# A post-norm decoder on one core: two of four batches prepared ahead of the Mamba loop, the other two's projections of u, dt and gate inside it

**Trace summary.** The page is one execution under the profiler, slowest core; times in us unless marked ns, Lnnn a source line. Parts: engine busy times, 40 slices in busy tenths (PEclk is TensorE's granted clock), DMA queues, the critical chain, the costliest instruction groups (busy, mean ns, idle before and its releaser), DMA issues.

```text
span 1243.7 us, 13940 instructions
## 1 busy us (share of the span) xinstructions
PE 1040.7 (84%) x4166; PEld 640.2 (51%) x4166; DVE 791.6 (64%) x1823; ACT 614.2 (49%) x1580; POOL 437.4 (35%) x673
## 2 busy tenths in 40 slices
PE   8868696897788899876999899889998999898790
PEld 3334353454444347552565646565665656674680
DVE  6369999885788213788476756665665766525235
ACT  4496787871454320324666456555665466511340
POOL 0037585873034400023324243425132431135351
PEclk9969898989887999887999999999998999989895
DMA  6112222220890000100000000000000000003973
GB/s 243 38 42 70 66 86 65 89 83 9 324 279 15 1 1 1 31 1 1 1 1 1 1 0 1 1 1 1 1 1 1 1 1 1 1 1 127 289 246 101
DMA packets 36569, 69.05 MB, mean 56 GB/s; under 512 B 3688, under 2 KB 21100, under 8 KB 35728
## 3 DMA queue, kind: packets, MB, share of 16 engines
q1 hardware_dynamic: 34240, 63.96, 16.2%
q0 software_dynamic: 2256, 4.21, 0.9%
HBM read 58.69 MB, written 17.72 MB: 61 GB/s over the span
## 4 chain that ended last, share of the span: by engine, by line
PE 32%; DVE 20%; ACT 10%; POOL 7%; issue 6%; DMA 4%; SPq 0%; POOLq 0%; DVEq 0%; ACTq 0%
PE psum L684 5%; PE psum L794 4%; PE psum L893 4%; PE psum L870 4%; DMA rows_to<-arena 3%; PE psum L828 3%; DVE arena L1720 3%; PE psum L818 2%; ACT arena L1280 2%; PE psum L692 2%; ACT arena L1137 2%; DVE arena L1731 2%; PE psum L883 2%; DVE arena L1560 2%; POOL rows_of L2063 1%
## 5 line engine op out<-in xcount | busy, mean ns | idle before, releaser
L1985 POOL TENSOR_TENSOR arena<-arena 128x1024 f32<-128x1024 f32 x64 | 151.3, 2374 | 139.4 <-DVE arena L1521 134.0
L1720 DVE TENSOR_REDUCE arena<-psum 128x1 f32<-128x512 f32 x128 | 87.9, 686 | 96.6 <-PE psum L870 53.4
L2027 POOL TENSOR_TENSOR arena<-arena 128x512 f32<-128x512 f32 x48 | 52.8, 1099 | 261.7 <-DVE arena L1699 261.4
L549 PE MATMUL psum<-arena 128*128 128x512 f32 x256 | 129.1, 640 | 12.6 <-POOL arena L1985 6.6
L893 PE MATMUL psum<-arena 128*128 128x256 f32 x512 | 123.9, 384 | 5.6 <-ACT arena L1295 5.6
L870 PE MATMUL psum<-arena 128*128 128x512 f32 x256 | 123.0, 606 | 2.7 <-ACT arena L1254 2.7
L893 PEld LDWEIGHTS psum<-arena 128*128 128x128 f32 x512 | 97.6, 192 | 46.1 <-issue 27.3
L1521 DVE TENSOR_TENSOR_SCAN arena<-arena,psum 128x1024 f32<-128x1024 f32 x42 | 95.5, 2277 | 21.3 <-PE psum L577 9.3
L1295 ACT ACTIVATE arena<-psum 128x512 f32<-128x512 f32 x128 | 73.4, 596 | 58.1 <-PE psum L883 57.3
L1280 ACT ACTIVATE arena<-psum,arena 128x512 f32<-128x512 f32 x128 | 98.5, 781 | 5.6 <-DVE arena L1722 5.6
L883 PE MATMUL psum<-arena 128*128 128x128 f32 x512 | 76.4, 280 | 26.7 <-DVE arena L1731 23.7
(11 more groups left out here) (267 smaller groups left out, 2084.0 us busy)
## 6 DMA issues: line engine op xcount, KB each, us to landing
arena<-bc_rows SPq DMA_DIRECT2D x64, 256.0 KB, 3.2
arena<-experts_of SPq DMA_DIRECT2D x31, 384.0 KB, 4.1
experts_of<-in_moe SPq DMA_DIRECT2D x3, 2048.0 KB, 25.2
arena<-in_attn SPq DMA_DIRECT2D x1, 5408.0 KB, 23.7
rows_of<-arena SPq DMA_DIRECT2D x1, 3983.5 KB, 41.4
arena<-in_ffn SPq DMA_DIRECT2D x1, 3136.0 KB, 10.3
arena<-in_in SPq DMA_DIRECT2D x4, 512.0 KB, 5.1
arena<-in_ctx SPq DMA_DIRECT2D x1, 2048.0 KB, 14.7
```

The lines of the kernel that those rows point to most:

```text
L549: mm = pe.matmul(bank(4 + j), ident, HC[:, it % 3, j * HALF:(j + 1) * HALF], start=(st == 0), stop=(st == NS - 1))
L1720: step(dve.tensor_reduce(nmax[:, g % 4:g % 4 + 1], bank(2 * (h % 2) + m), AX.X, ALU.max, negate=True))
L1985: pool.tensor_tensor(HC[:, it % 3, :].rearrange("p (m t) -> p m t", m=2), H[:, it % 2, :].rearrange("p (m t) -> p m t", m=2), CB[:, it % 4 ...
```

**Old kernel.**

| what | value |
|---|---|
| median of 3 runs | 1247.54 us |
| the profiled execution | 1245.48 us |
| its span | 1243.7 us |
| TensorE / VectorE / ScalarE / GpSimd busy | 84% / 64% / 49% / 35% |
| first and last scan of the loop start at | 66.1 and 287.0 us |
| 64 scans, each | 2.29 us |
| granted TensorE clock, mean | 0.931 |

**Reference program.**

```python
proj = x @ W_in.T
xs, z = jnp.split(proj, 2, axis=-1)
xp = jnp.pad(xs, ((0, 0), (d_conv - 1, 0), (0, 0)))
conv = conv_b
for k in range(d_conv):
    conv = conv + xp[:, k:k + l, :] * conv_w[:, k]
u = silu(conv)
x_dbl = u @ W_x.T
dt_r = x_dbl[..., :dt_rank]
Bm = x_dbl[..., dt_rank:dt_rank + d_state]
Cm = x_dbl[..., dt_rank + d_state:]
dt = jax.nn.softplus(dt_r @ W_dt.T + b_dt)
A = -jnp.exp(A_log)
dA = jnp.exp(dt[..., None] * A)
dBu = dt[..., None] * Bm[:, :, None, :] * u[..., None]
...
h = dA_t * h + dBu_t                       # a scan over time, for each of 16 states
y = jnp.einsum('bds,bs->bd', h, C_t)
...
y = jnp.moveaxis(ys, 0, 1) + u * D
y = y * silu(z)
return y @ W_out.T
```

**Patch.** The preparation is now done for the first two batches (columns 0 to 511, HALF), with the second half's projection of x and its convolution still ahead of the loop. The Silu of the second half's u, its rank, B/C, dt and z projections are done inside the loop, through PSUM bank 7, at the places that `BESIDE` lists as (quarter, state); ScalarE copies each out one step later. The convolution's last tap and bias are now applied by ScalarE as it evicts x's projection. The gate's Silu is applied later, in two calls on what was copied out plain. The softplus of quarters 2 and 3 starts at (1, 5) and (2, 4) in place of (1, 2) and (2, 2). The load of x goes from the start to step 24, and some buffers move. Also changed and not shown: eight semaphores of the last layer's reload become two, and `YS` shares its place with `U`.

```diff
-DT_BANKS = (4, 6, 0, 4)
+DT_BANKS = (2, 3, 0, 2)
+Z_BANKS = (4, 5, 3, 1)
...
 def dve_terms(it):
     return it + 1 - act_terms(it)
+BESIDE = {(0, 6): ("rank",), (0, 8): ("bc",), (0, 10): ("ut", 1, 0), (0, 12): ("ut", 1, 1), (0, 14): ("bt", 1),
+          (1, 0): ("dt", 4), (1, 2): ("dt", 5), (1, 4): ("dt", 6), (1, 6): ("dt", 7), (1, 8): ("z", 4),
+          (1, 10): ("ut", 2, 0), (1, 12): ("ut", 2, 1), (1, 14): ("z", 5), (2, 0): ("z", 6), (2, 2): ("z", 7),
+          (2, 10): ("ut", 3, 0), (2, 12): ("ut", 3, 1)}
+PLACE = {what: n for n, what in enumerate([("bt", 0), ("ut", 0, 0), ("ut", 0, 1)] + list(BESIDE.values()))}
...
-        SPZ = view((wa_start, NBLK * T)).rearrange("p (m t) -> p m t", m=NBLK)
+        SPZ = [view((at, T)).rearrange("p (m t) -> p m t", m=2)
+               for at in (X_[0], X_[0] + T, TTTW_[0], TTTW_[0] + T)]
...
             for it in range(STEPS):
+                if it == 24:
+                    sp.wait_ge(S["side_copied"], PLACE["bc",] + 1)
+                    sp.dma_start(bc_rows[:, HALF:], BCF[0:2 * NS, HALF:]).then_inc(S["bc_out"], 16)
+                    sp.wait_ge(S["dt_ready"], 2)
+                    sp.dma_start(arena[:, X_[0]:X_[0] + X_[1]], dram["x"]).then_inc(ld["x"], 16)
+                    sp.wait_ge(S["bc_out"], 32)
...
+                def project_z(b, n, m):
+                    for k in range(KD):
+                        mm = pe.matmul(bank(b), w_inT[:, k, DI + m * P:DI + (m + 1) * P], XT[:, k, n * HALF:(n + 1) * HALF],
+                                       start=(k == 0), stop=(k == KD - 1))
+                    return mm
+                def rank(m):
+                    pe.wait_ge(S["u_ready"], m + 1)
+                    return project_u(0, 0, RANK, 0, m)
...
+                pe.wait_ge(ld["in"], 32)
+                for m in range(NBLK):
+                    project_x(0, m)
+                pe.wait_ge(ld["in_x1"], 16)
+                project_x(1, 0)
                 pe.wait_ge(ld["mamba"], 16)
...
+                pe.wait_ge(S["xs_copied"], 4)
+                rank(0)
+                rank(1)
+                project_x(1, 1)
+                rank(2)
+                rank(3).then_inc(S["dbl_ps"], 1)
+                project_u(1, RANK, 2 * NS, 0, 0)
                 pe.wait_ge(S["dtr_copied"], 1)
...
+                for m in range(2):
+                    project_dt(DT_BANKS[m], 0, m).then_inc(S["dt_ps"], 1)
+                project_x(1, 2)
+                for m in range(1, NBLK):
+                    mm = project_u(1, RANK, 2 * NS, 0, m)
+                mm.then_inc(S["dbl_ps"], 1)
+                project_x(1, 3)
+                project_dt(DT_BANKS[2], 0, 2).then_inc(S["dt_ps"], 1)
                 pe.wait_ge(S["spz_ready"], 1)
-                project_dt(3)
-                pe.wait_ge(S["spz_ready"], NBLK)
+                project_dt(DT_BANKS[3], 0, 3).then_inc(S["dt_ps"], 1)
+                pe.wait_ge(ld["in_z"], 16)
+                pe.wait_ge(S["xs_copied"], 6)
+                pe.wait_ge(S["spz_ready"], 2)
+                pe.wait_ge(S["bc_ready"], 2)
+                for m in range(NBLK):
+                    project_z(Z_BANKS[m], 0, m).then_inc(S["z_ps"], 1)
...
+                def beside(what):
+                    pe.wait_ge(S["side_copied"], PLACE[what])
+                    if what[0] == "bt":
+                        if what[1] == 0:
+                            pe.wait_ge(S["bc_copied"], 1)
+                        for t in range(4):
+                            at = what[1] * HALF + t * P
+                            mm = pe.transpose(psum[:, 7, t * 2 * NS:(t + 1) * 2 * NS], BCF[0:2 * NS, at:at + P],
+                                              ident[0:2 * NS, 0:2 * NS])
+                    elif what[0] == "ut":
+                        k, r = what[1:]
+                        n, q = k // 2, k % 2
+                        pe.wait_ge(S["dt_ready"], k + 1)
+                        for t in range(2):
+                            for j in range(2):
+                                at = n * HALF + (2 * r + t) * P
+                                mm = pe.transpose(psum[:, 7, (2 * t + j) * P:(2 * t + j + 1) * P],
+                                                  DTU[:, 2 * q + j, at:at + P], ident)
+                    elif what[0] == "rank":
+                        pe.wait_ge(S["u_ready"], NBLK + 1)
+                        for m in range(NBLK):
+                            mm = project_u(7, 0, RANK, 1, m)
+                    elif what[0] == "bc":
+                        for m in range(NBLK):
+                            mm = project_u(7, RANK, 2 * NS, 1, m)
+                    elif what[0] == "dt":
+                        mm = project_dt(7, 1, what[1] - NBLK)
+                    else:
+                        mm = project_z(7, 1, what[1] - NBLK)
+                    mm.then_inc(S["side_ps"], 1)
...
+                pe.wait_ge(S["xs_copied"], 8)
                 spread_b(0)
-                turn_dtu(0, 0)
-                turn_dtu(0, 1)
+                beside(("bt", 0))
+                beside(("ut", 0, 0))
+                beside(("ut", 0, 1))
+                pe.wait_ge(S["spz_ready"], 4)
+                pe.wait_ge(S["z_copied"], NBLK)
                 for it in range(STEPS):
-                    k, st = it // NS, it % NS
+                    at = divmod(it, NS)
                     if it + 1 < STEPS and not on_act(it + 1):
                         spread_b(it + 1)
                     if on_act(it):
                         turn_term(it)
-                    if st in (8, 9) and k + 1 < 4:
-                        turn_dtu(k + 1, st - 8)
+                    if at in BESIDE:
+                        beside(BESIDE[at])
...
+                def take_x(n, m):
+                    g = 4 * n + m
                     act.wait_ge(S["proj_ps"], g + 1)
+                    if g == 0:
+                        act.wait_ge(ld["mamba"], 16)
+                    act.activation(U[:, m, n * HALF:(n + 1) * HALF], bank(g), ACT.Identity,
+                                   scale=conv_w[:, m, DCONV - 1:DCONV], bias=mb["conv_b"][:, m:m + 1])
                     act.activation(XS[:, m, 2 * n:2 * n + 2, DCONV - 1:], bank(g).rearrange("p (b t) -> p b t", b=2),
                                    ACT.Copy).then_inc(S["xs_copied"], 1)
-                def gate(g):
-                    m, n = g // 2 - 4, g % 2
-                    act.wait_ge(S["proj_ps"], g + 1)
-                    act.activation(ZS[:, m, n * 512:(n + 1) * 512], bank(g % 8), ACT.Silu).then_inc(S["z_ready"], 1)
                 def inner(m):
                     act.wait_ge(S["conv_done"], m + 1)
-                    act.activation(U[:, m, :], U[:, m, :], ACT.Silu).then_inc(S["u_ready"], 1)
+                    act.activation(U[:, m, 0:HALF], U[:, m, 0:HALF], ACT.Silu).then_inc(S["u_ready"], 1)
+                take_x(0, 0)
+                take_x(0, 1)
+                take_x(0, 2)
                 inner(0)
+                take_x(0, 3)
                 inner(1)
-                gate(8)
-                gate(9)
+                take_x(1, 0)
                 inner(2)
-                for g in range(10, 14):
-                    gate(g)
                 inner(3)
-                gate(14)
-                gate(15)
-                act.wait_ge(S["dbl_ps"], 2)
-                act.activation(DTR, bank(0, 2), ACT.Copy).then_inc(S["dtr_copied"], 1)
+                take_x(1, 1)
+                act.wait_ge(S["dbl_ps"], 1)
+                act.activation(DTR[:, 0:HALF], bank(0), ACT.Copy).then_inc(S["dtr_copied"], 1)
                 act.activation(a_neg, a_log, ACT.Exp).then_inc(S["a_exp"], 1)
...
+                take_dt(0)
+                take_dt(1)
+                act.wait_ge(S["spz_ready"], 2)
                 softplus_in(0)
...
+                take_x(1, 2)
+                softplus_log(0)
+                take_x(1, 3)
+                take_dt(2)
+                take_dt(3)
+                for m in range(NBLK):
+                    act.wait_ge(S["z_ps"], m + 1)
+                    act.activation(ZS[:, m, 0:HALF], bank(Z_BANKS[m]), ACT.Copy).then_inc(S["z_copied"], 1)
                 act.wait_ge(S["a_ready"], 1)
                 act.wait_ge(S["spz_ready"], NBLK)
+                act.wait_ge(S["z_copied"], NBLK)
+                beside(("bt", 0))
                 decay(0)
-                turned(0, 0)
-                turned(0, 1)
+                beside(("ut", 0, 0))
+                beside(("ut", 0, 1))
                 term(1)
                 for it in range(STEPS):
-                    k, st = it // NS, it % NS
+                    at = divmod(it, NS)
                     if it + 1 < STEPS:
                         decay(it + 1)
                     if it + 2 < STEPS and on_act(it + 2):
                         term(it + 2)
-                    if st == 2 and k + 1 < 4:
-                        softplus(k + 1)
-                    if st in (8, 9) and k + 1 < 4:
```

(131 more changed lines are left out.)

36 lines of the change are left out of this document (17 added, 19 removed).

**Outcome.** Slower: a run takes 0.71% more time than it did.

The changed kernel takes 1256.22 us (8 runs, 1254.36 to 1258.52) against 1246.16 us of before in the same comparison: ratio 1.0071, 95% interval 1.0053 to 1.0089. It is slower. A step of the loop is written (quarter, state). Where an engine sits idle for something it needs, the text says that it stands.

What follows compares the result with a forecast made beforehand. The loop was taken as close to bound by VectorE, busy 55.5 of 60 us. Terms -19 + 3 + 5.5 + 5 + 3 = -2.5 us gave 1245 us, less 1.5 for overlapping stalls: 1243.5 us, range 1230 to 1257.

Steps and rivals of the forecast that it cites:

- Gain ahead of the loop, 19 us: Preparation up to the first scan: work on the path halves, first scan at about 47 us instead of 66.1, gain 19 us.
- Split of the second half's B and C on VectorE, 3 us: In the loop, VectorE gets the second half's three parts, adding 3 us.
- Two Silus and a table load at (0, 2), 5.5 us of stand: ScalarE at (0, 2): two Silus of 2.0 us each and a 1.28 us table load add 5.5 us of stall.
- Late softpluses and the gate's second Silu, 5 us in all: ScalarE: 3.3 us more at (2, 4), and softpluses of quarters 2 and 3 no longer beside VectorE's gate work; 5 us together.
- TensorE's 17 us of projections, 3 us of waits: Projections in the loop, reckoned as 17 us, mostly in TensorE's free 12 us per 60, but in bursts: 3 us of waits.
- 1.5 us off for stalls that overlap each other: Taken off the 1245 us sum because stalls overlap each other: 1.5 us.
- The layers behind the Mamba block keep their time.: Behind the loop: the later layers were claimed to take the same time as before.
- strongest rival: TensorE's 3.4 us bursts and late softpluses hold the scan in full: loop +29 us, 1257 us; slower by over 0.5%: 0.22.

**Why the prediction was wrong.**

The prediction said 1243.5 us, within 1230 to 1257, and gave slower by over 0.5% a chance of 0.22. The kernel took 1256.2 us, 0.7% more than before. The time is inside the range, the direction missed. The main cause of the outcome: the first scan starts 18.2 us earlier, and the loop of scans then takes 23.4 us longer (244.4 against 221.0). Most of that, 5.2 and 12.0 us, is time in which the scan stands behind long ScalarE blocks that were put into the loop or moved in it. Steps of the loop are written (quarter, state), and a stand is time that an engine sits idle for something it needs.

- **Gain ahead of the loop, 19 us.** Right in size, 18.2, and partly by luck: the forecast had B and C ready at 30 us and 17 us from there to the first scan, and the trace has 32.9 and 15.0, two misses that cancel. Six other executions of kernels with the same preparation began scanning at 47.3 to 51.0 us, a gain of 15.0 to 18.8. ScalarE's first eviction now needs a conv weight and waits for a load that landed at 11.3 to 12.7 us, which the forecast passed over. That is 1.4 us of the spread, and the rest arose behind it.
- **Split of the second half's B and C on VectorE, 3 us.** Measured 3.75.
- **Two Silus and a table load at (0, 2), 5.5 us of stand.** Right: 5.2. With the Silus left out the kernel took 1249.8 us, ratio to before 1.0020 in place of 1.0071, and the loop was 5.5 us shorter.
- **Late softpluses and the gate's second Silu, 5 us in all.** This step failed: it measured 12.0. Scan (1, 7) stood 9.07 us, where the softplus of that quarter had cost 1.09 before, and scan (2, 6) stood 4.01, where the scan had not stood. Two things were wrong. First, the ScalarE blocks alone cost 8.6 us: with the copy out of bank 7 moved ahead of the softplus, the scans still stood 5.69 and 4.00 us for ScalarE. Second, the forecast counted no wait of TensorE for ScalarE here. The softplus at (1, 5) stands in front of the copy that frees bank 7, and TensorE waits for this copy with the scan's term queued behind it. That is the other 3.4 us: with the copy moved ahead, TensorE's stand fell from 6.80 to 2.30 us and the loop was 3.5 us shorter, but the time, 1257.3 us in four runs from 1249.1 to 1260.1, does not show it. With softpluses and projections moved to earlier steps both stands were gone, the kernel took 1251.6 us (ratio 1.0025) and the loop 239.4. So 5.0 of the 12 us went with the late places, and the rest came back as stands at (1, 1), (1, 9), (1, 10) and (2, 4).
- **TensorE's 17 us of projections, 3 us of waits.** About right: 23.4 - 3.75 - 5.2 - 12 leaves 2.4. With the ten projections left out the loop was 2.1 us shorter. The forecast's count, 16 matmuls of 0.86 us and four projections of 1.72, adds up to 20.6; the kernel has 12 and four, 17.2, the sum that it used.
- **1.5 us off for stalls that overlap each other.** No run shows such an overlap. One at a time, leaving out the Silus, moving the softpluses and leaving out the projections shortened the loop by 5.5, 5.0 and 2.1 us, 12.6 in all, and together by 14.1.
- **"The layers behind the Mamba block keep their time."** Right up to the last layer, where the changed kernel was still 5.3 us behind, as at the end of the loop. Wrong by 4.25 us in all: 2.8 of it is the last layer's reload, whose eight semaphores had become two, so that the first add waits for four reloads. From its issue to the first store it took 15.2 us against 12.4, and 11.1 with one semaphore each. With that alone put back the time was 1255.1 us, so in the time it is not shown. The other 1.4 us came up in the last layer ahead of that reload, and their cause stays open.

The prediction had named this outcome as its strongest rival: the late softpluses and TensorE's bursts each hold the scan in full, the loop gets 29 us longer and the time 1257 us. The softpluses did so, and TensorE's own work did not.

In the profiled pair the parts add up: -18.2 + 23.4 + 4.25 = 9.5 us, the difference of the two spans. With Silus and projections left out, the softpluses moved and the shared semaphores undone, all in one kernel, it took 1239.9 us, ratio 0.9935: the gain ahead of the loop is real, and what was put into the loop costs more. Some 5.6 us of that kernel's loop, beyond the split of B and C, were not taken apart by a run. Its trace has 2.39 us of stand at (2, 4), behind the gate's second Silu which it kept, 2.46 us at (1, 10) (1.17 before) and smaller ones.

**What to carry to other kernels.**

Work moved beside a loop costs what it holds back on each engine's queue, and not its share of idle time: ask of each inserted piece which short instruction is queued behind it and who waits for that one. A single buffer handed between two engines ties them: put the copy that frees it ahead of long work on the copying engine. And read the small edits at the far end of a diff, such as loads that come to share a semaphore, with the same care.

**What the runs showed of the hardware.**

A stand costs TensorE twice. TensorE stood 6.80 us while it waited for the copy behind the softplus. The projection after the stand took 2.07 us, where the same work took 1.02 us at 131.90. The granted clock (the third number from the end of a row) was 0.50 there, 1.2 GHz, and 1.00, 2.4 GHz, at 131.90:

```profile
131.90:133.00 1.10, 1.10 (x5) 0.57 (x4) 1.10 (x1) 0.00 (x0) 0.00 (x0) 1.00 0.26 88
144.19:146.20 2.01, 2.01 (x3) 0.98 (x4) 0.00 (x0) 2.00 (x3) 0.00 (x0) 0.50 0.03 9
```

The Trainium skill, page "TensorE: Matmul & The Clock Gate", section "Part 1: The HAM clock gate", has the clock of an idle TensorE at half, and the two durations agree.

Layers that no edit touched ran at other granted clocks in one of the kernels. The rows are of the second cross attention, about 300 and 390 us behind the loop's end. They give the stretch and its length, busy us and count of TensorE, its weight loads, VectorE, ScalarE and GpSimd, then granted clock, DMA share and GB/s. First the kernel before, then the one with Silus and projections left out, softpluses moved and one semaphore for each reload:

```profile
585.00:625.00 40.00, 36.32 (x128) 19.84 (x126) 20.31 (x59) 23.58 (x70) 12.75 (x37) 0.98 0.00 1
...
675.00:695.00 20.00, 16.33 (x75) 11.06 (x74) 11.48 (x32) 12.71 (x25) 3.54 (x6) 1.00 0.00 1
```

```profile
577.00:617.00 40.00, 36.24 (x126) 20.08 (x124) 19.27 (x53) 23.10 (x69) 12.75 (x37) 0.94 0.00 1
...
667.00:687.00 20.00, 17.32 (x75) 12.52 (x74) 11.88 (x33) 12.59 (x25) 4.21 (x6) 0.90 0.00 1
```

The clock is 0.98 and 1.00 in one, 0.94 and 0.90 in the other. From 577 to 701 us, across these stretches, the second kernel's lead over the kernel before shrank from 8.9 to 4.8 us; it had been 9.7 at 424 us, was 3.5 at 842 and 4.6 at 1098. The changed kernel itself ran these stretches at 0.99 and 1.00 and kept its distance of 5.3 us. The kernel before itself took 1244 to 1256 us over its runs, its mean clock falling from 0.934 to 0.924 as the time rose. So a saving of 3 us inside the loop need not show in the time, which may be why the copy moved ahead of the softplus shortened the loop by 3.5 us and not the time. Why the clock differs there was not tested.
